# Issuing the second sequence's query and key loads after the first group's shift rows

### What does this kernel compute?

```python
h = _L0_tok_ref(x, L0_tok_weight)            # ternary embedding
h = h + _L0_attn_ref(_layernorm(h), ...)     # the attention below
h = h + _L0_ffn_ref(_layernorm(h), ...)      # top 2 of 8 experts
h = h + _L1_attn_ref(_layernorm(h), ...)     # attention with a position bias
h = h + _L1_ffn_ref(_layernorm(h), ...)      # weights of +1 and -1

def _L0_attn_ref(x, Wq, bq, Wk, bk, Wv, bv, Wo, bo, gamma, beta):
    q, k, v = (split_heads(x @ W + b) for W, b in ((Wq, bq), (Wk, bk), (Wv, bv)))
    att = jnp.einsum('bhtd,bhsd->bhts', q, k) * (1.0 / math.sqrt(Dh))
    att = jax.nn.softmax(jnp.where(causal[None, None], att, -jnp.inf), axis=-1)
    y = jnp.einsum('bhts,bhsd->bhtd', att, v).transpose(0, 2, 1, 3).reshape(B, T, N_EMBD) @ Wo + bo
    return (y - mu) * jax.lax.rsqrt(var + EPS) * gamma + beta
```

### What does the change do?

The wait for the second sequence's stores and the two loads of its stacks (1,536 KB each) move behind the four loads for the attention's output (`output.load`) and the shift rows of group 0. Both kernels issue the same DMAs.

```diff
+                output.load(sp)
+                shift_rows(0)
                 stacks.wait_stored(sp, 1)
                 stacks.load(sp, 1)
-                output.load(sp)
-                shift_rows(0)
                 for group in range(GROUPS):
                     b, g = place(TPS * group)
                     if b == 0:
                         stacks.store(sp, SEQS - 1, g)
                     if group + 1 < GROUPS:
                         shift_rows(group + 1)
```

### What does the profiler show before the change?

How to read it: one execution, slowest core, us unless ns; L and a number is a source line. 1 busy time by engine, 2 the same in 40 slices (tenths; PEclk the granted TensorE clock), 3 DMA queues, 4 the chain that set the end, 5 groups by cost and what they waited for, 6 DMA issues and landing times. The chain is left out here.

```text
span 1278.8 us, 23957 instructions
## 1 busy us (share of the span) xinstructions
PE 1005.2 (79%) x8166; PEld 739.4 (58%) x8167; DVE 677.0 (53%) x1917; ACT 593.4 (46%) x1127; POOL 221.8 (17%) x329
## 2 busy tenths in 40 slices
PE   0004839888774299999999749599999999599998
PEld 0003703333364199999999637477777777254554
DVE  2448667777375511111111086799999994733431
ACT  2344315666632043233232243699999994322221
POOL 5003005433431122232222120020000000200000
PEclk9999959999985599999999969799999999799999
DMA  8990974310092265555555239824040002000000
GB/s 309 427 398 26 298 217 117 108 52 2 2 289 74 83 218 174 185 180 173 192 172 192 94 129 274 235 69 101 2 101 3 2 3 58 1 17 0 16 17 17
DMA packets 79851, 160.72 MB, mean 126 GB/s; under 512 B 18956, under 2 KB 59476, under 8 KB 76436
## 3 DMA queue, kind: packets, MB, share of 16 engines
q1 hardware_dynamic: 75252, 147.27, 35.6%
q0 software_dynamic: 4512, 12.33, 3.0%
HBM read 124.90 MB, written 34.47 MB: 125 GB/s over the span
## 5 line engine op out<-in xcount | busy, mean ns | idle before, releaser
L1878 ACT ACTIVATE experts_h_t<-experts_ps_h,b1c 128x128 f32<-128x128 f32 x312 | 89.0, 368 | 223.2 <-PE experts_ps_h L1830 223.2
L1131 ACT ACTIVATE attn_core_prob<-attn_core_neg,attn_core_row_min 128x512 f32<-128x512 f32 x256 | 173.8, 718 | 3.6 <-DVE attn_core_row_min L1175 3.6
L1175 DVE CUSTOM_DVE_ANT_0 attn_core_neg<-attn_core_ps_s,neg_rel 128x512 f32<-128x512 f32 x256 | 168.7, 681 | 12.4 <-PE attn_core_ps_s L1075 10.6
L1084 PE MATMUL attn_core_ps_t<-ident,attn_core_prob 128*128 128x128 f32 x1024 | 159.3, 278 | 0.6 <-ACT attn_core_prob L1131 0.4
L1830 PEld LDWEIGHTS experts_ps_h<-experts_x_t,feed_w_of 128*128 128x128 f32 x1248 | 146.6, 193 | 2.5 <-issue 0.6
L1830 PE MATMUL experts_ps_h<-experts_x_t,feed_w_of 128*128 128x128 f32 x1248 | 146.9, 276 | 0.3 <-DVE experts_x_t L1899 0.3
L1841 PE MATMUL experts_ps_y<-w_all,experts_h_t 128*128 x624 | 141.0, 379 | 0.0
L1084 PEld LDWEIGHTS attn_core_ps_t<-ident,attn_core_prob 128*128 128x128 f32 x1024 | 118.6, 142 | 36.0 <-ACT attn_core_prob L1131 25.2
L966 DVE CUSTOM_DVE_ANT_0 attn_core_junk<-attn_core_ps_s,neg_causal 128x384 bf16<-128x384 f32 (+3 forms) x256 | 113.6, 485 | 42.8 <-PE attn_core_ps_s L841 41.6
L1841 PEld LDWEIGHTS experts_ps_y<-w_all,experts_h_t 128*128 128x128 f32 x624 | 115.6, 190 | 14.2
L922 ACT ACTIVATE attn_core_prob_t<-attn_core_ps_t 128x1024 f32<-128x1024 f32 (+1 forms) x96 | 83.9, 878 | 68.2 <-PE attn_core_ps_t L865 67.1
(11 more groups left out here) (241 smaller groups left out, 1583.1 us busy)
## 6 DMA issues: line engine op xcount, KB each, us to landing
feed_w_of<-in_L_ffn_w SPq DMA_DIRECT2D x39, 1024.0 KB, 4.9
embed_ring<-in_L_tok_weight SPq DMA_DIRECT2D x16, 2000.0 KB, 15.1
qk_scratch<-attn_qk_parts SPq DMA_DIRECT2D x32, 384.0 KB, 4.4
attn_q<-qk_scratch SPq DMA_DIRECT2D x6, 1536.0 KB, 9.3
attn_k<-qk_scratch SPq DMA_DIRECT2D x6, 1536.0 KB, 15.8
qk_scratch<-attn_qk_parts SPq DMA_DIRECT2D x32, 256.0 KB, 4.3
w_all<-in_L_ffn_w SPq DMA_DIRECT2D x8, 1024.0 KB, 11.9
qk_scratch<-attn_qk_parts SPq DMA_DIRECT2D x32, 128.0 KB, 5.1
```

What stands on the lines that cost most here:

```text
L1084: last = nc.tensor.transpose(ps_t[n % BANKS][:, kt * P:(kt + 1) * P], prob[:, slot, kt * P:(kt + 1) * P], ident[:])
L1131: nc.scalar.activation(prob[:, slot, 0:width[i]], neg[:, slot, 0:width[i]], ACT.Exp, bias=row_min[:, slot:slot + 1], scale=-1.0).then_inc( ...
L1175: nc.vector.tensor_tensor_reduce(neg[:, slot, 0:width[i]], ps_s[n % BANKS][:, 0:width[i]], neg_bias[:, lo:lo + width[i]], 1.0, BIG, ALU.ad ...
L1878: last = nc.scalar.activation(h_t[:, s, m, :], ps_h[s][m // PER_BANK][:, m % PER_BANK, :], ACT.Relu, bias=b1c[:, bass.ds(e * HC + m, 1)])
```

### How fast was the old version?

| | |
|---|---|
| median of 3 runs | 1281.77 us (1276.58 to 1283.45) |
| the profiled execution's own time | 1280.6 us |
| its span | 1278.8 us |
| TensorE matmul busy | 1005.2 us, 79% of the span |
| VectorE busy | 677.0 us, 53% |
| ScalarE busy | 593.4 us, 46% |
| scores by query in the first attention (L841) | 172.8 to about 333 us |
| scores by key (L865) | from 191.3 us on |
| shift rows (L791) | 32 DMAs, 184.5 to 337.0 us, 1.6 / 1.7 / 6.0 us to landing (least, median, most) |

### Faster or slower?

New time over old: 1.0042, so close to no change.

| | before | after |
|---|---|---|
| median of 20 runs | 1281.27 us | 1285.74 us |
| ratio of the two kernels | | 1.0042, 95% interval 1.0033 to 1.0051 |
| the profiled execution's own time | 1280.6 us | 1287.86 us |
| its span | 1278.8 us | 1286.1 us |

The ratio is formed over the runs and is not the quotient of the two medians, which differ by 4.5 us; it corresponds to 5.4 us (0.0042 x 1281.27), its interval to 4.2 to 6.5 us, and it is clear of noise. One of the 20 runs of after took 1392.53 us at a lower granted clock (0.82 in the mean, the others about 0.93) and is left out of the ratio.

What follows compares the result with a forecast made beforehand. TensorE, busy 3.76 of 4 us behind group 0's first matmuls, was taken to hardly absorb a delay. A 4.4 us stall traded for about 7 us gave net +3 us; forecast 1284 us, range 1278 to 1290 us.

Steps and rivals of the forecast that it cites:

- Group 0 starts 4.4 us earlier: Opening of the first attention: group 0's shift rows meet an idle queue, so TensorE starts at 186.9 us, 4.4 us earlier.
- The load lands near 201.3 us, the store behind it adds 2.5 us, and group 1 starts near 204.3 us, 3 us later than before: Start of group 1 in the first attention: a stall of about 7 us replaces one of 4.4 us, net +3 us.
- The store's term: Stores of the fourth sequence's first block (0.79 MB), following the loads: about 2.5 us more, to 203.8 us.
- They are late because they stand behind these bytes, in a queue that would otherwise be empty: Group 1's shift rows, issued near 194.6 us, stand behind the 3 MB of loads and 0.79 MB of stores.
- The rival that small rows don't wait for large loads: Group 1's rows arrive 2.3 us after issue, leaving 4.4 us gained and 1277.4 us; no separate chance given.
- The stall may keep the clock down, which adds under 1 us: Group 1 after the new stall: a clock staying at 0.50 adds under 1 us (10.1 against 9.4 us a group).

### Why was the prediction right in its size and missed in two of its steps?

The main cause of the slowdown (median 1285.74 against 1281.27 us; ratio 1.0042, interval 1.0033 to 1.0051, which is 4.2 to 6.5 us) is that the change puts 3.15 MB of loads in front of group 1's two 4 KB shift rows, for which its matmuls wait, and these rows then take 9.1 us to land instead of 1.7; TensorE stands for 7.9 us one group later than before, and the pause also drops its clock. With only a quarter of the loads in front of these rows and the rest spread over later groups, the stall vanished, group 1 started 6.6 us earlier, and the kernel took 1278.84 us, ratio 0.9995 (0.9980 to 1.0010) to the kernel before.

1. *Group 0 starts 4.4 us earlier.* Right: its matmuls started 2.44 us after the issue of its rows, where 2.34 was forecast, and 4.3 us earlier than before.
2. *The load lands near 201.3 us, the store behind it adds 2.5 us, and group 1 starts near 204.3 us, 3 us later than before.* Right in size: 203.95 us, 2.6 us later; the load of the keys landed 15.2 us after its issue, at 201.6 us. The stall was 7.9 us where about 7 were forecast, because TensorE was through with group 0 at 196.1 us and not at 197.0: group 0 took 9.1 us before the stall instead of 10.1, as the clock rose earlier (0.68 in the mean of 188 to 192 us). The rows came no sooner for that. The store's term was 2.0 us: with the store moved behind the rows they landed 7.1 us after their issue instead of 9.1.
3. *They are late because they stand behind these bytes, in a queue that would otherwise be empty.* Right in the bytes, wrong in tying the delay to the queue. The rival that small rows don't wait for large loads fell: they took 9.1 us. But with the loads on ScalarE's queue, issued once group 0's rows had landed, and nothing ahead of group 1's rows in SyncE's, these rows still took 8.0 us, landed within half a microsecond of the end of the keys' load, and the kernel took 1285.72 us, ratio 1.0043 (1.0027 to 1.0059). The load under way counts on either queue. The Trainium skill's page "DMA: Bandwidth & Descriptors", section "Queues, rings and completion order", says that both queues feed the same 16 engines, and that a transfer's semaphore increment lands only after every earlier write of that engine, across its queues. The trace agrees in the landing times, but that rule isn't what held these rows: no packet of SyncE's queue moved for 6.0 of the 8.0 us, so their data were late and not only their signal. The same section of the Trainium skill's page has each engine taking packets in turn from its queues, and draining a whole packet, typically 9 to 17 descriptors, before it switches. The profile counts 224 packets for the two loads on ScalarE's queue, 7 for each load on each of the 16 engines if they are spread evenly (an estimate), so by that section a whole load may be one such turn: rows on another queue wait out the load under way, but not one queued behind it. The traces agree with both halves. The rows above waited for the keys' load, which was under way. Two rows issued at the same moment as the queries' load on the other queue took 8.8 and 9.4 us and landed with it, 5 us or more before the keys' load, although one of them was issued 0.25 us after that load too. No run varied the size of a load on the other queue, so this reading is argued and not shown.
4. *The stall may keep the clock down, which adds under 1 us.* Wrong in size: it added 1.7 us. The clock had risen to 1.00 (2.4 GHz) in group 0, fell to 0.50 (1.2 GHz) while TensorE stood still, and was low for the start of group 1. The forecast took the cost from before, where group 0 at 0.50 took only 0.7 us longer than group 1; but the clock had come back before that group's end (0.84 in the mean of 196 to 200 us). After the change the stretch up to the turn of group 2's minima took 5.48 us instead of 3.79, 1.7 us more. With 34 matmuls filling the stall the rows came as late, but the clock stayed at 1.00 and that stretch took 3.78 us. In two of the other runs with a stall the clock stayed low for longer: with the store moved behind the rows group 1 took 13.95 us instead of 9.36, so the cost varies from trace to trace. The Trainium skill's page "TensorE: Matmul & The Clock Gate", section "HAM oscillation — how this bites in real kernels", describes the same course, a wait for DMA that lets the clock drop and makes the next block of matmuls start slow; the trace agrees, with 7.9 us of waiting and a group that starts at 0.50.

The sum as measured: 2.6 us (start of group 1) and 1.7 us (clock) give 4.3 us, at the low end of the measured 4.2 to 6.5 us. The forecast of 1284 us was itself 0.8 us below its own sum, 1281.77 + 3 = 1284.8 us. A further 1.1 us in the trace at group 2 is mostly one wait of 0.96 us for rows that landed in up to 3.1 us instead of 1.7. Such late landings also occur in the kernel before (one stall of 1.26 us at 281 us) and one to four times in every other trace, at different groups; why is open, and it isn't shown that the change makes them more frequent. The low clock at the start of the routing stage, 2.2 us of the profiled pair, isn't of the change for certain either: it is also there in the trace of the kernel that spreads the loads over later groups, whose time equals that of the kernel before, and absent with the matmuls that fill the stall. A longer clock drop in some executions, as in the 13.95 us above, may add to the 4.3 us; that is only argued, and the interval doesn't require it.

### What carries over to other kernels?

A small transfer on the critical path waits for the large ones ahead of it in its own queue, and here also for a large one already under way from another queue, so moving a large load from in front of one small transfer puts it in front of the next: ask which is the next one and whether the bytes are through by then (here 3.15 MB took 15.7 us, longer than the 9.4 us of a group). Another issuing queue didn't help; cutting the load into pieces that fit between two small transfers did. The two together, pieces on the other queue, were not tried. And a stall of TensorE costs more than its own length where the clock was up before it: add the slower matmuls behind it, taken from the same kind of stretch at either clock.

### What did the runs show of the hardware that was not expected?

- A 4 KB transfer on a queue with nothing else in flight took 8.0 us while 3.15 MB issued earlier on another queue were under way, against 1.7 us with idle engines, and none of its queue's packets moved in the first 6.0 us; two of them issued at the same moment as a 1.5 MB load on the other queue took 8.8 and 9.4 us, the load 9.2.
- The granted clock fell from 1.00 to 0.50 within a stall of 5.9 to 7.9 us in each of the traces with a stall of group 1 that began at 1.00, and came back at different times: with the change it was back at 1.00 in the stretch from 208 us, 4 us after TensorE started again, and with the store moved behind the rows it was still 0.50 up to 212 us, 10.6 us after; group 1 took 12.17 and 13.95 us.
- Shift rows of 4 KB that mostly land in 1.7 us took 2.1 to 3.4 us in one to four single groups of every trace, that of the kernel before too, and made TensorE wait up to 1.4 us; no cause was found.
